# The Mamba output product in three products of rounded parts instead of one full-precision product

## What was changed

The gated values and the scaled output weights are each split into a high part, rounded by ScalarE to the type `F32R`, and a low part, the remainder, by VectorE. Each of the four products of a unit becomes three (high by high, high by low, low by high), into the same PSUM bank. The weights are split once, in `prepare`; the gated values once per unit, the high part ahead of the squares in ScalarE's list, the low part ahead of `out_var` in VectorE's. The helper `mm3` is the one that the projections use.

```diff
@@ -787,6 +787,8 @@
         m2 = two("m2", [P, NH, L])
         blk = two("blk", [P, NH, P])
         yz = two("yz", [P, ZT, P])
+        yh, yl = two("yh", [P, ZT, P], F32R), two("yl", [P, ZT, P], F32R)
+        wouth, woutl = sb("wouth", [P, ZT, D], F32R), sb("woutl", [P, ZT, D], F32R)
         y2 = two("y2", [P, ZT, P])
         y2a = sb("y2a", [P, 2, P])
         y2b = two("y2b", [P, P])
@@ -1012,10 +1014,18 @@
                     dve.wait_ge(s["y"], g + 1)
                     dve.wait_ge(s["zact"], 4 * (g // 4) + 4)
                     if g >= 2:
-                        dve.wait_ge(s["out"], g - 1)
+                        dve.wait_ge(s["yz_lo"], g - 1)
                         dve.wait_ge(s["y2"], g - 1)
                     dve.tensor_tensor(yz[g % 2][:, :, :], psY[:, :, :], zs[(g // 4) % 2][:, :, P * (g % 4):P * (g % 4) + P],
                                       ALU.mult).then_inc(s["yz"], 1)
+
+            def gated_low(g):
+                if unit_ok(g):
+                    dve.wait_ge(s["yz_hi"], g + 1)
+                    if g >= 2:
+                        dve.wait_ge(s["out"], g - 1)
+                    dve.tensor_tensor(yl[g % 2][:, :, :], yz[g % 2][:, :, :], yh[g % 2][:, :, :].bitcast(F32),
+                                      ALU.subtract).then_inc(s["yz_lo"], 1)
 
             def out_var(g):
                 if unit_ok(g):
@@ -1061,6 +1071,7 @@
                 if j == 3:
                     low(p + 2, 0)
                     low(p + 2, 1)
+                gated_low(g - 1)
                 out_var(g - 2)
                 if p == -2 and j == 2:
                     prepare()
@@ -1075,6 +1086,8 @@
                 dve.tensor_scalar(A[:, :], A[:, :], -1.0, None, ALU.mult).then_inc(s["a_set"], 1)
                 for q in range(ZT):
                     dve.tensor_scalar(wout[:, q, :], wout[:, q, :], normw(q), None, ALU.mult).then_inc(s["wout_set"], 1)
+                dve.wait_ge(s["wout_hi"], 1)
+                dve.tensor_tensor(woutl[:, :, :], wout[:, :, :], wouth[:, :, :].bitcast(F32), ALU.subtract).then_inc(s["wout_lo"], 1)
 
             schedule(slot)
 
@@ -1089,6 +1102,8 @@
             act.activation(wh[:, :, 0:DI], w[:, :, 0:DI], ACT.Copy).then_inc(s["z_hi"], 1)
             act.wait_ge(s["w_in"], 16 * WIN)
             act.activation(A[:, :], rows[:, 1, :], ACT.Exp).then_inc(s["a_exp"], 1)
+            act.wait_ge(s["wout_set"], ZT)
+            act.activation(wouth[:, :, :], wout[:, :, :], ACT.Copy).then_inc(s["wout_hi"], 1)
 
             def high(q, k):
                 if quad(q):
@@ -1153,6 +1168,13 @@
                         r = slice(L * b, L * b + L)
                         i = act.activation(blk[g % 2][r, :, r], m2[g % 2][r, :, :], ACT.Copy)
                     i.then_inc(s["blk"], 1)
+
+            def gated_high(g):
+                if unit_ok(g):
+                    act.wait_ge(s["yz"], g + 1)
+                    if g >= 2:
+                        act.wait_ge(s["out"], g - 1)
+                    act.activation(yh[g % 2][:, :, :], yz[g % 2][:, :, :], ACT.Copy).then_inc(s["yz_hi"], 1)
 
             def squares(g):
                 if unit_ok(g):
@@ -1172,18 +1194,21 @@
                     first_tap(p + 1, 1)
                     blocks(g)
                     softplus_ln(p + 1)
+                    gated_high(g - 1)
                     squares(g - 1)
                     first_tap(p + 1, 2)
                 elif j == 1:
                     first_tap(p + 1, 3)
                     first_tap(p + 1, 4)
                     blocks(g)
+                    gated_high(g - 1)
                     squares(g - 1)
                     decay(p + 1, 0)
                     first_tap(p + 1, 5)
                 elif j == 2:
                     decay(p + 1, 1)
                     blocks(g)
+                    gated_high(g - 1)
                     squares(g - 1)
                     conv_act(p + 1, 0)
                     gate_act(p + 1, 0)
@@ -1294,13 +1320,14 @@
 
             def output(g):
                 if unit_ok(g):
-                    pe.wait_ge(s["yz"], g + 1)
+                    pe.wait_ge(s["yz_lo"], g + 1)
                     if g == 0:
-                        pe.wait_ge(s["wout_set"], ZT)
+                        pe.wait_ge(s["wout_lo"], 1)
                     else:
                         pe.wait_ge(s["f_out"], g)
                     for m in range(ZT):
-                        pe.matmul(psO[:, 0:D], yz[g % 2][:, m, :], wout[:, m, :], start=(m == 0), stop=(m == ZT - 1))
+                        mm3(pe, psO[:, 0:D], (yh[g % 2][:, m, :], yl[g % 2][:, m, :]), (wouth[:, m, :], woutl[:, m, :]),
+                            m == 0, m == ZT - 1)
                     pe.wait_ge(s["y2b"], g + 1)
                     pe.matmul(SSQ, y2b[g % 2][:, :], ones[:, :], start=True, stop=True).then_inc(s["out"], 1)
```

More of the change, by code:

```diff
@@ L807, in mamba_phase @@
             "w_in", "abc_in", "z_in", "later_in", "consts", "abc_hi", "abc_lo", "z_hi", "z_lo", "a_exp", "a_set", "skip_set",
-            "wout_set", "stats", "aggr", "var", "rstd", "xn", "added", "turned", "xt_hi", "xt_lo", "dt_mm",
+            "wout_set", "wout_hi", "wout_lo", "yz_hi", "yz_lo", "stats", "aggr", "var", "rstd", "xn", "added", "turned", "xt_hi", "xt_lo", "dt_mm",
             "sp_v", "sp_min", "sp_exp", "sp_u", "sp_ln", "sp_c", "sp_s", "dt", "dtri", "ta", "logs", "dec", "mix",
```

## The computation

```python
y = ys.transpose(1, 0, 2, 3) + D[None, None, :, None] * xs
y = y.reshape(b, l, D_INNER)                       # D_INNER = 512
y = y * silu(z)
y = y * jax.lax.rsqrt(jnp.mean(y * y, axis=-1, keepdims=True) + EPS) * norm_w
return y @ out_proj_w.T                            # 512 -> 256
```

## Baseline

| | |
|---|---|
| time, median of 3 runs | 1734.79 us (1731.22 to 1736.21) |
| profiled execution: its time, its span | 1736.85 us, 1735.0 us |
| mean granted clock of TensorE | 0.866 of full |
| busy share: TensorE, weight load, VectorE, ScalarE, GpSimd | 79%, 69%, 69%, 45%, 40% |
| Mamba phase | from about 776 us to about 1004 us of the span |
| 845 to 1000 us: busy TensorE, VectorE, ScalarE, GpSimd | 121.50, 68.78, 81.06, 61.44 us of 155 |

### Its profile

How to read it: one execution, slowest core, us unless ns; L and a number is a source line. 1 busy time by engine, 2 the same in 40 slices (tenths; PEclk the granted TensorE clock), 3 DMA queues, 4 the chain that set the end, 5 groups by cost and what they waited for, 6 DMA issues and landing times. The chain is left out here.

```text
span 1735.0 us, 29759 instructions
## 1 busy us (share of the span) xinstructions
PE 1374.4 (79%) x9318; PEld 1198.7 (69%) x9319; DVE 1203.1 (69%) x2892; ACT 777.9 (45%) x2062; POOL 702.7 (40%) x589
## 2 busy tenths in 40 slices
PE   2869999999999999985777868989901879877770
PEld 1657888888888888864566657888801869877770
DVE  5459999999999999944544348787640755676643
ACT  1336656666656665642654523333311346443340
POOL 2134444444444444422334444444348440343306
PEclk9989999999999999996888977676655889978895
DMA  9411001100010011001000000000034321121014
GB/s 325 147 35 36 28 27 29 32 27 27 27 34 27 27 30 31 23 24 55 1 1 1 1 1 1 1 0 0 1 134 153 104 79 36 61 97 36 25 42 140
DMA packets 52246, 82.71 MB, mean 48 GB/s; under 512 B 7328, under 2 KB 36960, under 8 KB 50144
## 3 DMA queue, kind: packets, MB, share of 16 engines
q1 hardware_dynamic: 32176, 41.34, 8.0%
q0 software_dynamic: 5376, 25.17, 4.2%
q10 hardware_dynamic: 14640, 15.53, 2.6%
HBM read 54.43 MB, written 27.59 MB: 47 GB/s over the span
## 5 line engine op out<-in xcount | busy, mean ns | idle before, releaser
L370 POOL TENSOR_TENSOR a_K<-a_r 128x512 f32<-128x512 f32 x128 | 174.6, 1364 | 239.8 <-DVE a_r L446 239.8
L27 PE MATMUL a_psK<-a_xh,wkh 128*128 128x256 f32 x512 | 159.0, 311 | 1.4 <-DVE a_xl L427 1.4
L1991 DVE CAST e_dh<-e_mid 128x256 fp32r<-128x256 f32 x168 | 82.9, 493 | 109.8 <-ACT e_mid L1946 109.8
L27 PE MATMUL e_ps<-e_xh,e_w1h 128*128 128x256 f32 x336 | 101.6, 302 | 65.9 <-ACT e_mid L1946 60.8
L29 PE MATMUL a_psK<-a_xh,wkl 128*128 128x256 f32 x512 | 145.9, 285 | 0.0
L28 PE MATMUL a_psK<-a_xl,wkh 128*128 128x256 f32 x512 | 145.6, 284 | 0.0
L633 PE MATMUL a_psS<-a_K,a_Q 128*128 128x289 f32 x512 | 138.2, 411 | 1.9 <-POOL a_K L370 1.9
L1946 ACT ACTIVATE e_mid<-e_ps,e_be 128x256 f32<-128x256 f32 x168 | 78.1, 475 | 109.0 <-DVE e_dl L1993 98.6
L412 DVE SCALAR_TENSOR_TENSOR a_cen<-a_C,a_mv,gb 128x256 f32<-128x256 f32 x128 | 119.5, 975 | 0.0
L1993 DVE TENSOR_TENSOR e_dl<-e_mid,e_dh 128x256 fp32r<-128x256 f32 x168 | 113.1, 673 | 5.7
L27 PEld LDWEIGHTS e_ps<-e_xh,e_w1h 128*128 128x128 f32 x336 | 66.6, 198 | 71.9 <-ACT e_mid L1946 64.2
(11 more groups left out here) (293 smaller groups left out, 4322.9 us busy)
## 6 DMA issues: line engine op xcount, KB each, us to landing
a_C<-in_ctx SPq DMA_DIRECT2D x64, 256.0 KB, 2.7
e_w<-in_e_w POOLq DMA_DIRECT2D x16, 1024.0 KB, 5.2
token_rows<-zero ACTq DMA_DIRECT2D x1, 6400.0 KB, 25.4
expert_rows<-zero ACTq DMA_DIRECT2D x1, 6400.0 KB, 45.0
expert_rows<-e_yr SPq DMA_DIRECT2D x23, 256.0 KB, 2.2
e_xs<-token_rows SPq DMA_DIRECT2D x22, 256.0 KB, 2.7
a_xt<-tail_values SPq DMA_DIRECT2D x64, 33.0 KB
X<-in_x SPq DMA_DIRECT2D x4, 512.0 KB, 7.7
```

The lines of the kernel that those rows point to most:

```text
L27: eng.matmul(out, a[0], b[0], start=start, stop=False)
L370: pool.tensor_tensor(K[j % 2][:, 2 * G:2 * G + 2, 0:256], r1[G][:, :, :], r2[G][:, :, :], ALU.add).then_inc(s["keys"], 1)
L1991: dve.tensor_copy(dh[:, f, :], mid[f % 2][:, :]).then_inc(s["hi"], 1)
```

## On the chip

New time over old: 1.0074, so slower.

The changed kernel takes 1750.31 us (median of 10 runs, 1742.73 to 1753.69) against 1736.01 us before (10 runs, 1731.22 to 1740.81): a ratio of 1.0074, 95% interval 1.0056 to 1.0093, which is 12.8 us more (9.7 to 16.1). The ratio compares the runs of the two kernels and not the two medians, which lie 14.3 us apart; the times by which the kernels of the experiments are over before are such ratios times the median before. The forecast was 1739.3 us with 1745.5 as its upper end, so the direction of the sum was right and its size far too small.

The account below looks back on a forecast made before the run. The Mamba stage was taken to be bound by a ring through all five engines, one turn per 128-token unit; 2.4 + 3.1 + 1.0 - 2.0 = +4.5 us gave 1739.3 us, range 1733.5 to 1745.5.

Parts of the forecast that it names:

- The split of the weights costs 2.4 us at the start: Ahead of the tokens' first low part, a ScalarE copy and a VectorE subtraction (1.17 us) in sequence: 2.4 us, all on the path.
- The high copy ahead of the squares costs 3.1 us in the last units: Last units, no projections left: the new 0.63 us ScalarE copy stands ahead of the squares in five turns, adding 3.1 us.
- The copy's turns are all that the last units lose: For the last units the sum counted only the new copy, 0.63 us in five turns: 3.1 us.
- The products save 2.0 us on the path: Output product: twelve rounded products replace eight full-precision passes, 0.28 us less, on the path in about six of sixteen units.
- The 0.8 us for a product at the low clock: Output product of a unit where the granted clock is low: rounded products save perhaps 0.8 us instead of 0.28 us.
- The copies cost 2.4 + 3.1 + 1.0 = 6.5 us: Mamba phase additions: 2.4 us at the weights' split, 3.1 us in the last units, 1.0 us at two changes of quad.
- the 1.0 us: At two changes of quad, GpSimd's norm power queues behind the sums and comes 0.6 us later: about 1 us, partly won back.
- VectorE's subtractions of the low parts cost little: Per unit on VectorE, the low parts' subtractions fall into its waits and cost little; no size was given.
- What the phase loses, the program loses, and no more: The Mamba phase's sum of +4.5 us was carried unchanged to the whole kernel time, giving 1739.3 us.

## Afterwards

### Why the prediction fell short

The main cause of the 12.8 us (9.7 to 16.1): the new copies (the rounded high parts, on ScalarE) and subtractions (the remainders, on VectorE) stand in line ahead of work that others wait for, and make the Mamba phase 7.1 us longer in the trace (233.99 against 226.86 us; 233.50 in a second trace of the changed phase). With the copies kept and the products put back to full precision that phase was 12.1 us longer than before; with the split of the weights moved later and the copy and subtraction of each unit moved behind the squares and the variance, it was 4.15 us longer. The rest, 5.7 us by subtraction (2.6 to 9.0), is lost outside that phase, in code that did not change; with nothing of the change and a delay of 8.1 us ahead of the attention phase that follows, the kernel lost 15.1 us (9.9 to 20.2). With the 7.1 us alone the time would have lain inside the forecast range, so it is the rest that put it outside.

- **The split of the weights costs 2.4 us at the start: right.** A ScalarE copy of 1.06 us and a VectorE subtraction of 1.23 us stand ahead of the first low part of the tokens. It came 19.94 us after the start of the phase against 17.51, and TensorE's wait for it grew from 4.72 to 7.07 us. With the split moved to the first quad's projections (a quad is four units of 128 tokens), the first low part came at 17.83 us.
- **The high copy ahead of the squares costs 3.1 us in the last units: right in mechanism.** In the last units, with no projections left, each engine waits for the next around a ring (VectorE's `finish`, which adds one unit's product to X, then mix, blocks, ScalarE's squares, GpSimd's sums and power, the next `finish`). A turn of the ring took 6.41 against 5.87 us, 0.54 for each and not 0.63, because back to back on ScalarE the squares start 0.54 us after the copy. Four such turns (2.2 us) and not five lead from unit 9 to unit 13.
- **The copy's turns are all that the last units lose: wrong.** Units 14 and 15 lost 1.0 us each, because their products ran at a granted clock of 0.50 (1.2 GHz) where they had run at 1.00 (2.4 GHz) before. With the copies kept and the products put back to full precision, the last two outputs were at the low clock too, 3.75 us each against 1.97. In all four traces in which the ring turned in 5.87 us, the last two outputs were at the high clock (3.6 us from `finish` to `finish`), in all three in which it turned in 6.4 us, at the low one (4.6 us with the rounded products, 5.5 us in full precision), and in the two with a ring of 6.22 us one was at the low clock and one at the high (4.9 to 5.0 us and 3.28 us). So the low clock here goes with the slower ring; that the ring causes it is not shown.
- **The products save 2.0 us on the path: too small.** The price of a product was right: 1.60 us for the row of twelve against 1.89 us for the eight passes, and where, with the order changed, the last output ran at the high clock, its turn took 3.28 us against 3.57. The 0.8 us for a product at the low clock stood without a row; 2.90 against 3.75 us were measured. With the copies alone the Mamba phase took 238.99 us, with the rounded products 233.99: 5.0 us less, 3.3 of it in the first ten units and 1.7 in the last two. How many outputs lay on the path is not told apart from that, since the two traces differ in their clock as well: 1.8 of the 3.3 us come at one unit, whose product in full precision met a clock of 0.69.
- **The copies cost 2.4 + 3.1 + 1.0 = 6.5 us: the term that was most mis-sized.** All copies without the rounded products cost 12.1 us: 2.4 at the entry, 3.9 in the first ten units (for which 1.0 was given), 2.1 in the ring and 3.7 in the two last units at the low clock. In the changed kernel the turns into units 4 and 8, two changes of quad such as the 1.0 us was meant for, took 12.23 and 9.80 us against 11.11 and 8.97, and turns beside them were shorter. The errors of the products and of the copies offset each other in part, so 4.5 us were forecast for the phase and 7.1 were lost.
- **VectorE's subtractions of the low parts cost little: not quite.** In three units of the changed kernel (4, 8 and 9) GpSimd's first sum of the squares took 1.15 to 1.21 us, where it took 0.73 to 0.74 before, beside such a subtraction. What this costs on the path was not measured by itself.
- **What the phase loses, the program loses, and no more: the step that put the time outside the range.** The sum was carried from the Mamba phase to the end of the program one to one, without a term for the phases behind it. The attention phase behind it took 262.38 us after and 258.39 before, with the same 1,536 matmul entries, while its granted clock kept changing between its two levels. The same phase with the same code took 255.2 to 264.5 us in the eight other traces that were taken, the kernel before among them. The run-to-run spread of one and the same kernel goes with the clock too: of the ten runs of the changed kernel the three fastest (1742.73 to 1745.01 us) had a mean granted clock of 0.863 or 0.864, the three slowest (1752.84 to 1753.69 us) 0.859 or 0.860. A pure delay of 8.1 us ahead of the attention phase cost 15.1 us (9.9 to 20.2), one of 12.1 us only 11.1 (7.6 to 14.8); and with 4 us of delay added, the changed kernel was 12.3 us over before (9.0 to 15.8), the same as without. So the runs speak for the time at which the next phase begins rather than for anything that the change itself does there. That is not shown: the intervals are several us wide, and the single traces put only part of the extra in the attention phase (+4.0, +1.6 and +3.0 us for the change and the delays of 8 and 4 us), take 264.1 and 255.2 us where the phase began nearly as late, and differ by up to 2.8 us from the kernel before already in the time at which the Mamba phase begins, ahead of every edit. The cause of the 5.7 us stays open.

The Trainium skill's page "TensorE: Matmul & The Clock Gate", in its Part 1, says that the gate passes half or all of the clock's pulses by how busy TensorE has lately been, and that what it looks at runs freely, so that one and the same kernel meets it at another phase from run to run. The two levels of 0.50 and 1.00 in the windows of the last outputs agree; that the phase at which a stage begins can cost several us is what the delays here suggest, and no run here shows the gate's own state.

What undoing the places gave: with the split moved and the squares ahead of the copy, the kernel was 3.3 us over before (0.5 to 6.1) and its Mamba phase 4.15 us. The change was still no gain, since the split of the weights cost 1.7 us in the first quad's projections, the ring lost 0.35 us per turn to GpSimd's delayed sum, and one of the last two outputs was at the low clock, which made them 1.1 us longer together.

### What to carry to other kernels

Here a product that is 0.3 us cheaper per unit on TensorE did not pay for the passes that split its operands. When each unit's result must be rounded and subtracted by the engines that also carry the loop to the next unit, count every new pass at its place in their lists, in the last units above all, where here nothing else hid it. In a kernel whose later phases run with a changing granted clock, do not carry a loss of a few microseconds to the end one to one: give the range the spread of those phases, here some 9 us between traces of the same code. A pure delay in the kernel before is a cheap control for that, but a single one with six runs has an interval of some 10 us.

### What was not expected of the hardware

- With VectorE's subtraction moved behind the squares, GpSimd's sum of 128 x 128 took 0.79 us beside that subtraction of two tensors in SBUF, and 0.46 us in the changed kernel, where it stood alone; it ended 0.32 us after the subtraction did, not far from the subtraction's end plus its own length. The Trainium skill's page "SBUF — State Buffer", under "Who interferes with whom", says that a VectorE instruction with two SBUF inputs contends with a GpSimd instruction that reads SBUF. The trace agrees: with the subtraction behind the squares, a turn of the ring of the last units took 6.22 us and not 5.87. The changed kernel shows the same on GpSimd's first sum, here 1.21 us where it took 0.73 before:

```profile
903.46 0.68 DVE L1027 TENSOR_TENSOR m_yl<-m_yz,m_yh 128x512 fp32r<-128x512 f32 x1
903.51 1.21 POOL L896 TENSOR_TENSOR m_y2a<-m_y 128x256 f32<-128x256 f32 x1 [4.37 <-ACT m_y L1184]
```

- A delay of 12.1 us cost the program less than one of 8.1 us did by their best values, 11.1 against 15.1 us, though the two intervals (7.6 to 14.8 and 9.9 to 20.2) overlap.
